# Turning the convolution's sums to tokens: a centring matrix product on TensorE against a transpose, with the mean found on ScalarE

**Trace summary.** One profiled execution on the slowest core, in us unless ns is written; L12 is line 12 of the kernel. 1 busy time (PEld: TensorE's weight loads), 2 busy tenths in 40 slices (PEclk: granted clock), 3 DMA queues, 4 the chain that ended last, 5 costly groups with the idle time before them and its releaser, 6 DMA issues.

```text
span 292.5 us, 5277 instructions
## 1 busy us (share of the span) xinstructions
PE 275.1 (94%) x1817; PEld 226.9 (78%) x1817; DVE 228.8 (78%) x487; ACT 156.0 (53%) x534; POOL 147.7 (51%) x221
## 2 busy tenths in 40 slices
PE   8899899899996969999999999999999999999993
PEld 6788787478593938695979697969788796977992
DVE  4888999977999957994899799869887874874710
ACT  1138465556553876944775576376546653540332
POOL 4699926873334454577457756756765110110121
PEclk9999999999999988999999999999999999999999
DMA  7993000005976100680058008500950394197101
GB/s 209 376 331 94 1 2 0 0 0 197 402 273 236 54 0 2 231 347 2 1 216 364 1 3 337 243 0 16 392 211 2 93 410 149 21 385 245 41 16 56
DMA packets 16668, 43.61 MB, mean 149 GB/s; under 512 B 1793, under 2 KB 11521, under 8 KB 12417
## 3 DMA queue, kind: packets, MB, share of 16 engines
q1 hardware_dynamic: 15136, 40.51, 37.6%
q10 hardware_dynamic: 1376, 2.76, 2.7%
q0 software_dynamic: 128, 0.00, 0.1%
HBM read 40.91 MB, written 2.36 MB: 148 GB/s over the span
## 4 chain that ended last, share of the span: by engine, by line
PE 76%; ACT 8%; DVE 7%; DMA 3%; issue 2%; POOL 2%; POOLq 0%; ACTq 0%; DVEq 0%
PE ps L586 31%; PE ps L488 12%; PE ps L570 5%; PE ps L561 4%; PE ps L582 4%; PE ps L512 4%; PE ps L564 4%; PE ps L577 4%; DMA third<-in_fwd 3%; PE ps L521 2%; DVE third L1451 2%; PE ps L496 2%; ACT xy L762 2%; PE ps L448 2%; PE ps L535 2%
## 5 line engine op out<-in xcount | busy, mean ns | idle before, releaser
L586 PE MATMUL ps<-w_out,third 128*128 128x128 f32 x704 | 89.6, 275 | 0.4 <-DVE third L1451 0.4
L586 PEld LDWEIGHTS ps<-w_out,third 128*128 128x128 f32 x704 | 83.9, 192 | 0.8 <-DVE third L1451 0.8
L1451 DVE TENSOR_TENSOR third<-ps,first 128x512 f32<-128x512 f32 x80 | 49.3, 682 | 2.0 <-DMA first<-gates 1.7
L1069 POOL TENSOR_TENSOR ve<-ssq,eps 128x4 f32<-128x4 f32 x15 | 3.0, 201 | 72.1 <-ACT xy L819 72.1
L787 ACT ACTIVATE first<-ps 128x512 f32<-128x512 f32 x32 | 19.1, 597 | 29.6 <-PE ps L561 15.4
L586 PE MATMUL ps<-w_out,second 128*128 128x128 f32 x192 | 26.7, 275 | 0.0
L582 PEld LDWEIGHTS ps<-w_out,first 128*128 128x128 f32 x128 | 20.6, 192 | 7.5 <-issue 7.5
L582 PE MATMUL ps<-w_out,first 128*128 128x128 f32 x128 | 24.7, 275 | 0.0
L586 PEld LDWEIGHTS ps<-w_out,second 128*128 128x128 f32 x192 | 24.0, 192 | 0.0
L780 ACT ACTIVATE xT<-ps 128x512 f32<-128x512 f32 x16 | 9.5, 596 | 26.3 <-PE ps L512 26.3
L1440 DVE TENSOR_TENSOR first<-ps,first 128x512 f32<-128x512 f32 x16 | 11.0, 687 | 16.1 <-PE ps L564 12.9
(11 more groups left out here) (239 smaller groups left out, 599.6 us busy)
## 6 DMA issues: line engine op xcount, KB each, us to landing
first<-gates SPq DMA_DIRECT2D x32, 1024.0 KB, 7.6
out<-xy SPq DMA_DIRECT2D x7, 256.0 KB, 5.2
third<-in_inv ACTq DMA_DIRECT2D x1, 1536.0 KB, 12.1
third<-in_fwd SPq DMA_DIRECT2D x2, 512.0 KB, 13.3
w_out<-in_L_ffn_w SPq DMA_DIRECT2D x2, 512.0 KB
xy<-in_L_attn_x SPq DMA_DIRECT2D x2, 384.0 KB, 11.2
xy<-in_L_attn_x ACTq DMA_DIRECT2D x1, 512.0 KB, 6.0
third<-in_fwd ACTq DMA_DIRECT2D x1, 512.0 KB, 8.3
```

What stands on the lines that cost most here:

```text
L586: last_ = mm(target[:, at], hs[(EXPERTS * n + e) % 16][:, at], w_out[l][:, 1 + e], start=False, stop=(e == EXPERTS - 1))
L1451: tt(hs[(EXPERTS * n + e) % 16], rows[:], wbc[n % 2][:, e], MUL).then_inc(scaled, 1)
```

**Old kernel.**

| | us |
|---|---|
| median of 3 runs | 296.07 |
| lowest and highest | 294.93, 296.91 |
| profiled execution, span from first to last instruction | 292.5 |
| TensorE matmuls busy | 275.1 (94%) |
| VectorE busy | 228.8 (78%) |
| ScalarE busy | 156.0 (53%) |
| GpSimd busy | 147.7 (51%) |

**Computes.**

```python
def _layernorm(x, axis=-1, eps=1e-05):
    m = jnp.mean(x, axis=axis, keepdims=True)
    v = jnp.var(x, axis=axis, keepdims=True)
    return (x - m) / jnp.sqrt(v + eps)
...
x = L0_attn_x                                   # (4, 1024, 128), float32
x = _layernorm(x + _L0_attn_ref(x, L0_attn_t))          # long convolution by FFT
x = _layernorm(x + _L0_ffn_ref(x, ...))                 # shared expert + top 2 of 8 experts
x = _layernorm(x + _L1_attn_ref(x, phazor, ...))        # convolution with a complex decaying filter
x = _layernorm(x + _L1_ffn_ref(x, ...))                 # shared expert + top 2 of 8 experts
return x
```

**Patch.** The matrix `centre` goes, and with it its load from DRAM. `tokens3` turns the tiles with the plain transpose that `channels` already uses. The mean is now found on ScalarE: four Copy activations with scale -1/128 and an accumulated row sum give minus the mean (`nm3`), and the four Squares take it as a bias from SBUF, each after the Copy of its tile. GpSimd scales the sum of squares and adds epsilon in one tensor_scalar, takes the root as before, and multiplies minus the mean by it (`sh3`). `normalise3` becomes an Identity activation with a scale and a bias from SBUF. The semaphore `pool_rs3` now counts two steps for each group.

```diff
-        centre = sb("centre", [P, P])
...
                 for t in range(TILES):
-                    last_ = mm(to_tok3[:, t * P:(t + 1) * P], zT[m % 2][:, t * P:(t + 1) * P], centre[:],
-                               start=True, stop=True)
+                    last_ = nc.tensor.transpose(to_tok3[:, t * P:(t + 1) * P], zT[m % 2][:, t * P:(t + 1) * P], ident[:])
                 last_.then_inc(z_ready, 1)
...
-            act.dma_start(centre[:], d["centre"]).then_inc(const_loaded, 16)
...
                 act.wait_ge(z_added, m + 1)
                 if m >= 2:
-                    act.wait_ge(pool_ve3, m - 1)
+                    act.wait_ge(pool_rs3, 2 * (m - 1))
                 for t in range(TILES):
-                    last_ = run(tile(m, t), to_tok3[:, t * P:(t + 1) * P], ACT.Square, scale=ROOT_P,
+                    run(tile(m, t), to_tok3[:, t * P:(t + 1) * P], ACT.Copy, scale=-1.0 / P,
+                        accum_out=nm3[m % 2][:, t:t + 1]).then_inc(meant3, 1)
+                for t in range(TILES):
+                    act.wait_ge(meant3, m * TILES + t + 1)
+                    last_ = run(tile(m, t), to_tok3[:, t * P:(t + 1) * P], ACT.Square, bias=nm3[m % 2][:, t:t + 1],
                                 accum_out=ssq3[m % 2][:, t:t + 1])
                 last_.then_inc(squared3, 1)
 
             def normalise3(m):
 
-                act.wait_ge(pool_rs3, m + 1)
+                act.wait_ge(pool_rs3, 2 * (m + 1))
                 for t in range(TILES):
-                    last_ = run(tile(m, t), to_tok3[:, t * P:(t + 1) * P], ACT.Copy, scale=rs3[m % 2][:, t:t + 1])
+                    last_ = run(tile(m, t), to_tok3[:, t * P:(t + 1) * P], ACT.Identity,
+                                bias=sh3[m % 2][:, t:t + 1], scale=rs3[m % 2][:, t:t + 1])
                 last_.then_inc(normed3, 1)
...
             def root3(m):
 
                 pool.wait_ge(squared3, m + 1)
-                tt(ve3[m % 2][:], ssq3[m % 2][:], eps[:, 0:TILES], ADD).then_inc(pool_ve3, 1)
+                ts_(ve3[m % 2][:], ssq3[m % 2][:], 1.0 / P, EPS, MUL, ADD).then_inc(pool_ve3, 1)
                 pool.wait_ge(pool_ve3, m + 1)
                 if m >= 2:
                     pool.wait_ge(normed3, m - 1)
                 tt(rs3[m % 2][:], ve3[m % 2][:], half_neg[:, 0:TILES], ALU.pow).then_inc(pool_rs3, 1)
+                pool.wait_ge(pool_rs3, 2 * m + 1)
+                tt(sh3[m % 2][:], nm3[m % 2][:], rs3[m % 2][:], MUL).then_inc(pool_rs3, 1)
```

More of the change, by code:

```diff
@@ L85, in constants @@
         "ident": np.eye(P, dtype=np.float32),
-        "centre": (np.eye(P) - 1.0 / P).astype(np.float32),
         "rank": np.tile(np.arange(EXPERTS, 0, -1, dtype=np.float32), (P, 1, 1)),
@@ L261, in build @@
         ssq, ve, rs = ([sb(f"{n}{i}", [P, TILES]) for i in range(2)] for n in ("ssq", "ve", "rs"))
-        ssq3, ve3, rs3 = ([sb(f"{n}{i}", [P, TILES]) for i in range(2)] for n in ("ssq3_", "ve3_", "rs3_"))
+        nm3, ssq3, ve3, rs3, sh3 = ([sb(f"{n}{i}", [P, TILES]) for i in range(2)]
+                                    for n in ("nm3_", "ssq3_", "ve3_", "rs3_", "sh3_"))
         stats1, sums1 = sb("stats1", [P, BATCH * NT, 6]), sb("sums1", [P, BATCH * NT, 2])
@@ L329, in build @@
         z_ready, z_added = sem("z_ready"), sem("z_added")
-        squared3, pool_ve3, pool_rs3, normed3 = sem("squared3"), sem("pool_ve3"), sem("pool_rs3"), sem("normed3")
+        meant3, squared3, pool_ve3, pool_rs3, normed3 = sem("meant3"), sem("squared3"), sem("pool_ve3"), sem("pool_rs3"), sem("normed3")
         stored = sem("stored")
@@ L677, in _ @@
             transform_block(1, "f", 2)
-            pe.wait_ge(const_loaded, 16 * 3)
+            pe.wait_ge(const_loaded, 16 * 2)
             pe.wait_ge(weights_loaded[0], 16 * (5 + STRIPS))
@@ L921, in _ @@
                 keep_filter(i)
-            act.wait_ge(const_loaded, 16 * 3)
+            act.wait_ge(const_loaded, 16 * 2)
             for scale in (-1.0, 0.5, -0.5):
```

**Outcome.** New time over old: 0.9919, so faster.

The changed kernel's median is 292.31 us over 11 runs, that of the kernel before 294.89 over 11: a ratio of 0.9919 with a 95% interval of 0.9894 to 0.9943, so 2.4 us less (1.7 to 3.1), 0.8%; the two medians as they stand differ by 2.6 us. The forecast was 2.0 us less, 0.7%. Each execution of the changed kernel is 1.8 us over its span, so only about half of the 3.6 us by which the median of before stood above its span lies outside the span; by the same 1.8 us its profiled execution took 294.3, less than any of the three runs of that table. The forecast is a difference and does not rest on this.

The account below looks back on a forecast made before the run. The prediction took TensorE to bound the kernel in slots 4 to 10. Its terms, 0.21 - 1.78 - 0.92 + 0.47 = -2.02 us, took 296.07 to 294.0 us, range 292.3 to 296.6.

Parts of the forecast that it names:

- TensorE: In tokens3, four transpose instructions instead of eight save 0.445 us per group, at most 3.56 us in all.
- ScalarE's block: squares3 gets 1.37 us longer: four Copies 1.00 us, four bias operands from SBUF 0.37.
- Slot 3: The longer block delays the copy that frees the bank for group 7: no gain, 0.21 us lost.
- Even slots: Slots 4, 6, 8 and 10 keep all of the 0.445 us saved on TensorE, 1.78 us together.
- Odd slots: Slots 5, 7 and 9: TensorE waits 0.14 us after the later Silu, so each gains 0.305, together 0.92 us.
- Slot 11: TensorE already waits for the Silu here, so the later Silu costs 0.47 us, once.
- Costed at nothing: The longer normalise3 on ScalarE is hidden by its wait for the next transposes: 0 us.
- Full gain: The bias hides behind the row sum's read, block only 1.00 us longer: -3.2 us, 292.9; chance 0.13.
- GpSimd past both scans: In slots 4, 6 and 8 GpSimd's power waits for both VectorE scans, costing 0.5 us: -1.5 us, 294.6; chance 0.10.
- ScalarE decides: Copies take 0.5 us apiece, block 2.37 longer, delaying slots 3, 5, 7, 9, 11: +3.0 us, 299.1; chance 0.07.
- The clock: TensorE's clock falls again from fewer instructions and new stalls: one fall -0.5 us, 295.6; three +2.5; chance 0.05.

Follow-up runs that it names:

- e1_turn_only: The changed kernel's plain transposes with the old norm, so the mean is not taken off: 290.34 us, ratio 0.9878 to the kernel before.
- e6_both: Changed kernel with slot 3's first copy moved ahead of the Squares and a one-element Silu loading the table early: 291.03 us, ratio 0.9858 to before.
- e3_copies_twice: The changed kernel with the four Copies of each group run twice: 297.55 us, ratio 1.0118 to the kernel before.
- e0_after: The changed kernel again, unaltered, beside the kernel before on one chip: 291.78 us against 294.26, ratio 0.9919.
- e7_no_bias: The changed kernel with Squares that take no bias from SBUF, the mean not taken off in the variance: 291.51 us, ratio 0.9874 to before.

**Why the prediction was right.**

- **Time and sign.** Forecast 2.02 us, slots 1.97 (2.05 without the 0.08 us at the start of slot 3), timed 2.4 (1.7 to 3.1), inside the range and, as forecast, about 1% or less. That the slots meet the forecast to 0.05 us is in part luck: slot 3 was 0.15 worse than forecast, the others together 0.09 better.
- **TensorE.** 3.56 us were forecast as the most that the change can give; the transposes alone gave 3.58 in the slots (3.66 corrected) and 3.6 timed.
- **ScalarE's block.** 1.37 us longer was forecast and measured at the table loads. The step between the operands, 0.09 us, held: without the bias the Squares start 0.25 apart, with it 0.34. That each operand from SBUF adds 93 ns is also what the Trainium skill says for an operand of one value per partition, "ScalarE: Activation LUTs", section "What ACT_TABLE_LOAD costs"; the 0.09 of these rows agrees.
- **Slot 3.** The mis-sized term: 0.21 us lost was forecast, 0.36 measured. Of the difference, 0.08 lies ahead of the change's first instruction (see under the table), and 0.07 is the sum of three errors in the step from the first copy to the second. First, the hand-over over four transposes was taken as 0.69 us from the row 104.92 of the earlier trace rows. That row is the place where the chain enters the copy, not the copy's start; the timelines of ScalarE and TensorE show

```profile
104.82 0.59 ACT L780 ACTIVATE xT<-ps 128x512 f32<-128x512 f32 x1
...
106.21 0.60 ACT L780 ACTIVATE xT<-ps 128x512 f32<-128x512 f32 x1 [0.33 <-PE ps L512]
...
105.55 0.63 PE L512 MATMUL ps<-ident,xy 128*128 128x128 f32 x4 [1.46 <-ACT xT L780]
```

  so it is 106.21 - 105.41 = 0.80 us, 0.11 more, and 0.81 was measured. Second, the first copy is recorded with 0.64 us and not 0.60. Third, and the other way, it started 0.09 us earlier than reckoned. The 0.1 us "at the end" of the four Squares in the earlier trace rows was no part of the block: there the copy waited for the transposes of group 6 on TensorE, which end at 131.53, 0.03 before it:

```profile
130.93 0.60 PE L512 MATMUL ps<-ident,xy 128*128 128x128 f32 x4
```

  With the turn shortened these come earlier, and the copy stands 0.25 us behind the last Square in e1_turn_only (131.02 to 131.27), not 0.34.
- **Even slots.** 0.445 each forecast, 0.45 measured.
- **Odd slots.** 0.305 gained each forecast, 0.33 measured; e1_turn_only has 0.46 there, so the stall is 0.13, forecast 0.14.
- **Slot 11.** 0.47 forecast and measured.
- **Costed at nothing.** The longer `normalise3` (0.34 us from start to start, forecast 0.35) was hidden. So was GpSimd's extra product.
- **Full gain** (rival 1) fell: the bias costs what the pairs of rows said. **GpSimd past both scans** (rival 2) did not happen in the changed kernel, since the power got in between the scans, and did in e6_both, at 0.05 us a slot where 0.15 was given. **ScalarE decides** (rival 3) had the right slope, 5 us for each us of block (5.08 in e3_copies_twice), but the four Copies overlap as forecast. **The clock** (rival 4) did not fall in slots 3 to 11 of the changed kernel, in four profiles; it did in e3_copies_twice, after a wait of 1.58 us. In some profiles it goes to 0.50 once more at the very end (from 288 us in e0_after), when TensorE's last products have ended (285.40) and nothing depends on it. The Trainium skill says that transposes do not count as busy for the clock as matmuls do ("TensorE: Matmul & The Clock Gate", section "Part 4: PE-mode transpose"). No effect of this shows here: slots 4 to 11 hold the full clock with four transposes for eight matmuls.

**What to carry to other kernels.**

When work moves off the bounding engine onto one with room, the room that counts is the wait just ahead of each hand-over back, not the idle share: ScalarE was 47% idle, and yet each 0.1 us added beyond the cover cost 0.1 us at five places. Against e1_turn_only, 1.37 us more of block cost 0.73 us in slot 3, 0.13 in the odd slots and 0.47 in slot 11, so the cover was 0.6, 1.2 and 0.9 us. Look for what stands behind the new work in that engine's order (here a copy that frees a bank, and a table load), and move it ahead of the new work; that recovered 1.47 of 1.6 us in the slots. And where the clock's falls scatter the total by more than the effect, compare the lengths of the touched stretches, which repeated to 0.01 us.

**What the runs showed of the hardware.**

- A small GpSimd operation that waits under one scan of VectorE took 1.98 us instead of 1.01 and ended 0.37 us before the second scan did, with the scans at 2.45 us together as before: L1094, three times in each profile of the changed kernel. It seems to get in between the two scans, which stand back to back, and to work beside the second. The other way round a scan does wait for a long GpSimd product: in slot 5 of e6_both the two scans take 3.40 us instead of 2.45, with L1114 running until 159.77:

```profile
158.63 3.40 DVE L1496 TENSOR_TENSOR_SCAN second<-col,second 128x512 f32<-128x512 f32 x2
...
158.50 1.27 POOL L1114 TENSOR_TENSOR second<-second,third 128x512 f32<-128x512 f32 x1
```

  A guess that fits both is that VectorE is held up only while GpSimd reads, of which a power of 128x4 has little. No run tests it.
- A copy right behind a long run of activations with a row sum is recorded longer: 0.60 to 0.61 us after four of them (before, e1_turn_only), 0.64 to 0.65 after eight, 0.68 after twelve (e3_copies_twice). The operand from SBUF is not the reason, since in e7_no_bias, where none of the eight has one, the copy has 0.65:

```profile
133.30 0.65 ACT L777 ACTIVATE xT<-ps 128x512 f32<-128x512 f32 x1
...
134.09 0.63 PE L511 MATMUL ps<-ident,xy 128*128 128x128 f32 x4 [0.18 <-ACT xT L777]
```

  TensorE's transposes start 0.14 us after the copy's recorded end here, in the changed kernel (137.27 to 137.41), and in the kernel before (105.41 to 105.55).
